# Shifted attention scores in 4 wide matmuls per sequence, from queries that DMAs lay out block-diagonally

**Profile.** The page is one execution under the profiler, slowest core; times in us unless marked ns, Lnnn a source line. Parts: engine busy times, 40 slices in busy tenths (PEclk is TensorE's granted clock), DMA queues, the critical chain, the costliest instruction groups (busy, mean ns, idle before and its releaser), DMA issues.

```text
span 515.2 us, 14138 instructions
## 1 busy us (share of the span) xinstructions
PE 444.8 (86%) x5878; PEld 357.7 (69%) x5878; DVE 345.7 (67%) x890; ACT 253.3 (49%) x545; POOL 212.8 (41%) x242
## 2 busy tenths in 40 slices
PE   1799999999999899899999999997985764999940
PEld 1467778888787676788888888895875653777620
DVE  5656667778878745477777778889764878653114
ACT  4766756766565533666656665453251000454510
POOL 3635668798991443224111112330241002757530
PEclk9899999999999999999999999998896785899995
DMA  7993051220000030040000000010340100234407
GB/s 220 374 368 101 3 164 45 85 84 3 3 3 3 1 109 1 1 98 3 3 1 1 3 2 2 3 42 0 126 122 22 67 2 12 64 100 134 124 28 243
DMA packets 26807, 35.66 MB, mean 69 GB/s; under 512 B 5292, under 2 KB 18808, under 8 KB 26488
## 3 DMA queue, kind: packets, MB, share of 16 engines
q1 hardware_dynamic: 23720, 30.48, 18.1%
q0 software_dynamic: 1280, 2.71, 2.0%
q10 hardware_dynamic: 1744, 1.58, 0.9%
HBM read 29.17 MB, written 5.58 MB: 67 GB/s over the span
## 4 chain that ended last, share of the span: by engine, by line
PE 70%; DVE 17%; issue 4%; ACT 4%; DMA 3%; POOL 1%; SPq 1%; DVEq 0%; ACTq 0%; POOLq 0%
PE bank L1422 9%; PE bank L704 5%; PE bank L2003 5%; PE bank L730 5%; PE bank L710 4%; PE bank L691 4%; PE bank L1466 3%; PE bank L1995 3%; PE bank L785 3%; PE bank L1453 3%; PE bank L1495 3%; PE bank L1485 3%; PE bank L773 2%; DVE at_nmax L554 2%; PE bank L154 2%
## 5 line engine op out<-in xcount | busy, mean ns | idle before, releaser
L554 DVE TENSOR_REDUCE at_nmax<-bank 128x4 bf16<-128x512 f32 x128 | 82.1, 683 | 30.4 <-PE bank L691 30.4
L473 ACT ACTIVATE at_p<-bank 128x512 f32<-128x512 f32 x128 | 70.3, 604 | 40.2 <-PE bank L710 40.2
L1278 POOL TENSOR_TENSOR li_yT<-li_yT,li_inv 128x512 f32<-128x512 f32 x16 | 20.3, 1269 | 91.0 <-DVE li_inv L1119 91.0
L704 PE MATMUL bank<-ident_b,at_nmax 128*128 128x128 bf16 x512 | 40.5, 223 | 0.8 <-ACT at_p L473 0.7
L1834 POOL DMA_INDIRECT mo_rows<-mo_table,mo_src_row x20 | 22.9, 1145 | 42.9 <-DVE mo_dst_row L2174 37.7
L704 PEld LDWEIGHTS bank<-ident_b,at_nmax 128*128 128x128 bf16 x512 | 32.0, 99 | 10.0 <-ACT at_p L473 7.6
L730 PE MATMUL bank<-at_p,at_v 128*32 128x128 f32 x1024 | 34.8, 276 | 1.6 <-issue 1.1
L2003 PE MATMUL bank<-mo_w,mo_h 128*128 128x128 f32 (+1 forms) x192 | 32.7, 291 | 0.3
L2003 PEld LDWEIGHTS bank<-mo_w,mo_h 128*128 128x128 f32 (+1 forms) x192 | 22.8, 168 | 11.9 <-issue 6.9
L730 PEld LDWEIGHTS bank<-at_p,at_v 128*32 128x32 f32 x1024 | 26.1, 109 | 5.8 <-issue 1.3
L154 PE MATMUL bank<-ident_b 128*128 128x128 bf16 x288 | 28.1, 269 | 1.4 <-DVE au_pick L1236 1.4
(11 more groups left out here) (286 smaller groups left out, 1171.2 us busy)
## 6 DMA issues: line engine op xcount, KB each, us to landing
fo_w<-in_up_stages SPq DMA_DIRECT2D x9, 512.0 KB, 8.6
fo_w<-in_down_stages SPq DMA_DIRECT2D x9, 512.0 KB, 4.5
at_k_ctx<-in_ctx_heads SPq DMA_DIRECT2D x1, 4096.0 KB, 22.8
mo_w<-in_L_ffn_W SPq DMA_DIRECT2D x16, 256.0 KB, 3.2
mo_planes<-mo_zeros SPq DMA_DIRECT2D x1, 2048.0 KB, 7.6
mo_table<-mo_n SPq DMA_DIRECT2D x1, 1088.0 KB, 4.0
x<-in_x SPq DMA_DIRECT2D x4, 256.0 KB, 3.3
au_ctx<-in_ctx SPq DMA_DIRECT2D x4, 256.0 KB, 3.2
```

The costliest lines, as they stand in the source:

```text
L473: act.activation(m.p[:, s % 2, J * g:J * g + J, :], bank_t[g][:, :].rearrange("p (j t) -> p j t", j=J), ACT.Exp, scale=scale).then_inc(exp ...
L554: dve.tensor_reduce(m.nmax[:, s % 2, J * g:J * g + J], bank_s[g % 2][:, :].rearrange("p (j t) -> p j t", j=J), AX.X, ALU.max, negate=True) ...
L704: pe.matmul(bank_t[g][:, j * T:(j + 1) * T], m.nmax[:, s % 2, h:h + 1].to_broadcast([T, T]), core.ident_b[:, :], start=(j == 0), stop=Fals ...
```

**Old kernel.**

| what | value |
|---|---|
| time, median of 3 runs (lowest to highest) | 519.99 us (517.31 to 522.89) |
| the profiled execution: its own time / its span | 517.0 us / 515.2 us |
| mean granted TensorE clock, as a share of full speed | 0.939 |
| busy share: TensorE, weight loads, VectorE, ScalarE, GpSimd | 86%, 69%, 67%, 49%, 41% |
| the chain that ended last: share of TensorE / of VectorE / of DMA | 70% / 17% / 3% |
| L710, share of that chain | 4% |
| bytes moved in the first four slices of 12.88 us each | 220, 374, 368, 101 GB/s |
| issue to landing of the 2 KB load of the key mask, early on a short queue | 2.2 us |

**Computes.**

```python
def _L0_attn_ref(x, mask, Wq, Wk, Wv, Wout):          # s = 128 positions, H = 16, DH = 8
    q = (x @ Wq).reshape(n, s, H, DH); k = (x @ Wk).reshape(n, s, H, DH); v = (x @ Wv).reshape(n, s, H, DH)
    attn = jnp.einsum('nqhd,nkhd->nqkh', q, k) * scale
    attn = jax.nn.softmax(attn, axis=-2)
    z = jnp.einsum('nqkh,nkhd->nqhd', attn, v).reshape(n, s, d)
    return x + jnp.einsum('nqd,de->nqe', z, Wout)
def _L0_xattn_ref(q, k, v, w_out, b_out):             # q = layernorm(x), k = v = ctx_1024
    scores = jnp.einsum('bhqd,bhkd->bhqk', qh, kh) * scale
    out = jnp.einsum('bhqk,bhkd->bhqd', jax.nn.softmax(scores, axis=-1), vh)
    return out.transpose(0, 2, 1, 3).reshape(B, S, E) @ w_out.T + b_out
x = x + _L0_attn_ref(_layernorm(x), ...)
x = x + _L0_xattn_ref(_layernorm(x), ctx_1024, ctx_1024, ...)
```

**Modification.** The shifted scores get plain keys as the stationary operand and block-diagonal queries as the moving one: one matmul of 512 columns (four heads of 128) for each row group, 4 for a sequence. The self-attention's plain keys are `at_kT`, which existed; those of the context are a new load of 1 MB, `at_kT_ctx`, issued by SyncE behind the 4 MB of `at_k_ctx`. The block-diagonal queries `at_q_j` have two buffers of four sequences each, which VectorE zeroes once at its start; for each group of four sequences, SyncE issues 16 DMAs inside SBUF, one for each head (8 partitions, 16 KB), when ScalarE has copied the group's queries. In SyncE's program those of groups 0, 1 and 2 stand behind all loads of the beginning, those of 3, 4 and 5 between the loads of `down_stages`, those of 6 and 7 behind the bias's way through memory. The bf16 scores keep the masked keys. Further waits: ScalarE's copy of a group's keys waits for the shifted scores of two groups before, that of its queries for the DMAs of two groups before.

```diff
@@ memory
+        self.kT_ctx = sb("at_kT_ctx", [D, B, T])
+        self.q_j = sb("at_q_j", [D, 2, J, Q, T])
@@ attention
+    SPREAD = 16 * G * J
+
+    def spread_queries(eng, g):
+        eng.wait_ge(copied, done_after["q", g])
+        if g >= 2:
+            eng.wait_ge(shifted, G * Q * (g - 1))
+        else:
+            eng.wait_ge(zeroed, g + 1)
+        for h in range(G * J):
+            heads = slice(DH * h, DH * h + DH)
+            eng.dma_start(m.q_j[heads, g % 2, h % J, :, :], m.q[heads, g % 2, :, :]).then_inc(q_spread, 16)
@@ sync
         sp.dma_start(m.k_ctx[:, :, :, :].rearrange("p b j t -> p (b j t)"), a["ctx_heads"]).then_inc(k_ctx_in, 16)
+        sp.dma_start(m.kT_ctx[:, :, :].rearrange("p b t -> p (b t)"), a["ctx_keys"]).then_inc(k_ctx_in, 16)
         sp.dma_start(f.down_w[:, :], a["W_conT"]).then_inc(down_in, 16)
...
         sp.dma_start(lin.wo[:, :, :], a["lin_WoT"].rearrange("(c p) e -> p c e", p=128)).then_inc(lin.loaded, 16)
+        for g in (0, 1, 2):
+            spread_queries(sp, g)
         sp.wait_ge(bias_folded, 2 * LO)
...
         for stage in range(STAGES):
+            if stage in (4, 6, 8):
+                spread_queries(sp, stage // 2 + 1)
             sp.wait_ge(folded, 2 * stage + 1)
...
+        spread_queries(sp, 6)
+        spread_queries(sp, 7)
         sp.wait_ge(bias_back, 32)
@@ scalar, copy_round
                 if kind == "k" and g >= 2:
                     act.wait_ge(k_made, Q * (g - 1))
+                if kind == "k" and g >= 2:
+                    act.wait_ge(shifted, G * Q * (g - 1))
+                if kind == "q" and g >= 2:
+                    act.wait_ge(q_spread, SPREAD * (g - 1))
@@ vector
+        for par in range(2):
+            dve.memset(m.q_j[:, par, :, :, :], 0.0).then_inc(zeroed, 1)
         dve.wait_ge(decay_in, 16)
@@ tensor
         def shifted_scores(s):
-            for j in range(J):
-                for g in range(G):
-                    mm = pe.matmul(bank_t[g][:, j * T:(j + 1) * T], keys(s, g)[:, j, :], queries(s, g),
-                                   start=False, stop=(j == J - 1), skip_group_check=True)
-                    if j == J - 1:
-                        mm.then_inc(shifted, 1)
+            if s % Q == 0:
+                pe.wait_ge(q_spread, SPREAD * (s // Q + 1))
+            for g in range(G):
+                k = m.kT[rows(g), s // Q % 2, s % Q, :] if s < B else m.kT_ctx[rows(g), s - B, :]
+                pe.matmul(bank_t[g][:, :].rearrange("p (j t) -> p j t", j=J), k,
+                          m.q_j[rows(g), s // Q % 2, :, s % Q, :], start=False, stop=True,
+                          skip_group_check=True).then_inc(shifted, 1)
```

More of the change, by code:

```diff
@@ L184, in __init__ @@
             "down_in bias_in small_in made zeroed stat varied rstd decay_ready raised normed x_res "
-            "k_made v_made filled copied scored maxed shifted exped pv_done mix_copied mixed rden_done o_done "
+            "k_made v_made filled copied scored maxed shifted exped pv_done mix_copied mixed q_spread o_done "
             "x_done folded bias_folded bias_out bias_back down_turned down_copied ff_normed ff_turned nT_copied "
@@ L191, in __init__ @@
         ends = [(x_in0, 16), (x_in1, 16), (x_in2, 16), (x_in3, 16), (ident_in, 16), (proj_in, 48), (mask_in, 16),
-                (out_in, 32), (decay_in, 16), (lin_in, 48), (ctx_in, 32), (k_ctx_in, 16), (up_in, 16), (down_in, 16),
-                (bias_in, 48), (small_in, 48), (made, 4), (zeroed, 3)]
+                (out_in, 32), (decay_in, 16), (lin_in, 48), (ctx_in, 32), (k_ctx_in, 32), (up_in, 16), (down_in, 16),
+                (bias_in, 48), (small_in, 48), (made, 4), (zeroed, 5)]
         ends += [(s, 32) for s in self.stage_in]
@@ L216, in attention @@
      down_in, bias_in, small_in, made, zeroed, stat, varied, rstd, decay_ready, raised, normed, x_res,
-     k_made, v_made, filled, copied, scored, maxed, shifted, exped, pv_done, mix_copied, mixed, rden_done, o_done,
+     k_made, v_made, filled, copied, scored, maxed, shifted, exped, pv_done, mix_copied, mixed, q_spread, o_done,
      x_done, folded, bias_folded, bias_out, bias_back, down_turned, down_copied, ff_normed, ff_turned, nT_copied,
@@ L455, in copy_round @@
                 if g == 0:
-                    act.wait_ge(zeroed, 3)
+                    act.wait_ge(zeroed, 5)
                 if g >= 2:
@@ L559, in divide @@
             dve.wait_ge(mixed, s + 1)
-            dve.reciprocal(m.rden[:, :], raw[:, :, DH]).then_inc(rden_done, 1)
-            dve.wait_ge(rden_done, s + 1)
+            dve.reciprocal(m.rden[:, :], raw[:, :, DH]).then_inc(o_done, 1)
+            dve.wait_ge(o_done, 2 * s + 1)
             dve.tensor_tensor(m.o[:, :, :], raw[:, :, 0:DH],
@@ L605, in vector @@
         dve.memset(m.v[:, :, :, :, :], 0.0).then_inc(zeroed, 1)
-        dve.wait_ge(zeroed, 1)
+        dve.wait_ge(zeroed, 3)
         ones = m.v[:, :, :, :, :].rearrange("p s b h w -> p (s b h w)")\
@@ L686, in scores @@
                 elif s == B:
-                    pe.wait_ge(k_ctx_in, 16)
+                    pe.wait_ge(k_ctx_in, 32)
             if s or pair:
@@ L707, in shifted_scores @@
         def shifted_scores(s):
-            for j in range(J):
-                for g in range(G):
-                    mm = pe.matmul(bank_t[g][:, j * T:(j + 1) * T], keys(s, g)[:, j, :], queries(s, g),
-                                   start=False, stop=(j == J - 1), skip_group_check=True)
-                    if j == J - 1:
-                        mm.then_inc(shifted, 1)
+            if s % Q == 0:
[5 more added lines that the diff above has]
+                          skip_group_check=True).then_inc(shifted, 1)
         def values(i):
             if i >= 2:
-                pe.wait_ge(o_done, i - 1)
+                pe.wait_ge(o_done, 2 * (i - 1))
             if i >= 3:
@@ L2349 @@
     arrays["ctx_heads"] = heads.reshape(D, B * J * T)
+    arrays["ctx_keys"] = np.ascontiguousarray(ctxT.reshape(D, B * T))
     arrays["L0_xattn_w_outT"] = np.ascontiguousarray(inputs["L0_xattn_w_out"].T)
```

**Predicted.** TensorE was taken to bound the attention loop. From 520 us: 24 us for the start, less 2 us for weight loads, plus 3 us for later groups, 545 us; less 2 us for vanished waits, 543 us, range 531 to 560 us.

**After the run.** The edit cost 11.6% of the run time.

With the change the kernel takes 578.35 us (median of 4 runs, 576.78 to 578.57) against 520.23 us before: 58.1 us or 11.2% more by the medians, ratio 1.116 with a 95% interval of 1.111 to 1.122. Executions of one kernel can fall into a faster and a slower state, and the ratios here are taken from the fast ones alone, so they need not be those of the medians. The prediction of 543 us had the direction, but the time is far outside the range of 531 to 560 us.

What follows compares the result with a forecast made beforehand.

Steps and rivals of the forecast that it cites:

- The wide matmuls overlap across the row groups: Shifted scores in the attention loop: 4 wide matmuls save only weight loads, 0.05 us a step, about 2 us in 32 steps.
- its dear side: Shifted scores: 512-column matmuls of different row groups don't overlap, each step pays over 1 us more, 580 us or above.
- The start: Steps 0 to 2: step 0 waits for copies behind all loads until near 48.5 us; step 2 at 58 us, 24 us late.
- The later groups: Query copies after the first group: near 1 us lost in each of four groups, 3 us in all.
- The landing, about 2 us: Copies of later groups: about 2 us to land, beside 7.5 us for sixteen issues at 0.43 us and their gaps.
- Waits of before that vanish, 2 us off: Waits of the kernel before, near 41 us and later, vanish in the start's delay: 2 us less.

**Why the prediction was wrong.**

The main cause of the 58.1 us is TensorE's wait for the copies of the queries. With the copies and their waits taken out the kernel took 516.5 us against 521.0 us; with all 128 copies made and only the wait taken out, the shifted scores computed as before, it took 519.6 us. The prediction had the cause, and missed its size by 35 us: the last step of the attention loop began 58.3 us late, where its terms made 23 us.

- **The wide matmuls overlap across the row groups: right.** The prediction took 0.05 us a step off and kept the case that they don't overlap as its dear side. They take 0.86 us of the chain against 0.91 us, and without the copies the kernel was no slower than before. The Trainium skill, "TensorE: Matmul & The Clock Gate", Part 3 (Packing small matmuls), has matmuls in different row groups overlap and gives 3.07 times the speed for four of them with 32 rows and 512 columns; the trace agrees that they overlap, with its 0.86 us for eight records, but has no run of them one after the other to take a factor from.
- **The start: right in kind, too small.** The prediction had step 0 wait until 48.5 us, two steps of 4.8 us behind it, and step 2 late by 24 us. Step 0 came at 52.05 us, since the last of the sixteen issues began at 50.04 us, and step 2 at 64.50 us, 30.8 us late. The 4.8 us a step had no row behind it: before the change the two steps took 11.37 us (22.30 to 33.67 us), and now 12.45 us. The 1.1 us more lie in the first of them, which began at half clock after 28.8 us without work. With half the copies step 0 still came at 49.45 us, behind the queued loads; with the first group's copies issued ahead of the large load it came at 35.80 us and the kernel took 555.8 us in one execution and 565.5 us in the other.
- **The later groups: the step that failed.** The prediction gave them 1 us each in cross-attention and nothing in self-attention, 3 us in all. They cost 7.0 us over the three groups of self-attention and 20.3 us over the four of cross-attention. One thing was priced too low and one was left out. An issue was priced at the 0.43 us of a load and is 0.62 us, with 0.04 us behind it, so that sixteen take 10.7 us and not 7.5 us. With 8 copies a group instead of 16, the queries of every second head left out, all these waits went, and the kernel took 543.7 us. And the clock behind a wait was not in the sum at all. A wait of 3 us in cross-attention was followed by some 6 us at 0.50, 1.2 GHz, which cost 3.05 us more; with matmuls of no use put into the wait the clock stayed up, the last step of the loop began 9.3 us earlier, and the kernel took 565.0 us. The Trainium skill, "TensorE: Matmul & The Clock Gate", What's actually happening, has an idle TensorE fall to 1.2 GHz and a busy one return to 2.4 GHz; the trace agrees, with granted clocks of 0.50 and 1.00, though with the first group's copies issued ahead of the large load two waits of 3.00 us left the clock at 1.00.
- **The landing, about 2 us: right in size.** It is 1.98 us from the start of the last issue to the landing. Sixteen full issues plus the landing thus count one issue twice, some 0.5 us at the prediction's price, too small to matter here. The Trainium skill, "DMA: Bandwidth & Descriptors", Anatomy of one DMA, puts the fixed cost of a transfer at about 2.0 us; that is for transfers issued by GpSimd, and the 1.98 us of SyncE's agree with it.
- **Waits of before that vanish, 2 us off:** no run isolates this.

The kernel with 8 copies a group took 543.7 us, almost the time that was forecast for sixteen, and in part by luck. Its delay was that of the start and nothing behind it, but the start cost 28.6 us at step 2 and not 24 us. The forecast had in effect priced the start and almost nothing of the loop.

**What to carry to other kernels.**

When data must be laid out anew by many small DMAs, price the producer's end to the consumer's start as (number of issues less one) x (time of one issue) + (landing, counted from the start of the last issue), with the issue's time from a row of the same kind of transfer, and compare it with the slack of each stage. Here 15 x 0.66 us + 2 us make 11.9 us, measured 12.3 us, against two steps of 4.3 us. If such transfers share a queue with a kernel's first loads, they can be held until the loads have landed: a copy that otherwise landed in 2.0 us took 4.55 us. Where a producer's chain repeats in a loop, a wait of TensorE can cost twice: its own length, and the steps at half clock behind it, if something that the next wait hangs on comes out of these steps.

**What the hardware showed that was not expected.**

- An issue of a copy inside SBUF of 8 partitions and 16 KB takes SyncE 0.62 us, that of a load 0.43 us. With 16 partitions and 32 KB its median is 0.59 us and sixteen take 10.9 us, so doubling width and bytes does not change it much. What makes it dearer than a load is open.
- Small issues can be slow behind loads that have not landed: with the copies put ahead of the 4 MB load, five of them took 9.72 us of the timeline. The load issued just before them landed 12.5 us after its issue.
- Idle waits of nearly the same length were followed by half clock in one group (2.97 us of wait, 2.09 us for the first shifted scores) and by full clock in another (3.00 us and 1.14 us), within one execution.
- Code that the edits leave alone took from 341.5 to 347.0 us behind the loop, so part of a difference between two single executions can lie where nothing was changed.
